# Attention and mixture-of-experts layer: three pieces of TensorE work moved to other places in its program

### What does this kernel compute?

```python
def _L0_cond_ref(x, mask, Wq, Wo):        # B=16, D=256, T=512, 8 heads of 32
    xt = jnp.transpose(x, (0, 2, 1))
    q = xt @ Wq.T
    qh = q.reshape(B, T, NH, dk).transpose(0, 2, 1, 3)
    scores = scale * jnp.einsum('bhqd,bhkd->bhqk', qh, qh)
    logits = (scores * cmask + (1.0 - cmask) * NEG) * rmask
    attn = jax.nn.softmax(logits, axis=-1)
    ctx = jnp.einsum('bhqk,bhkd->bhqd', attn, qh)
    ...
    return jnp.transpose(ctx @ Wo.T, (0, 2, 1))

def _L0_ffn_ref(hidden_states, ...):      # H=512, I_MOE=352, I_SH=1408, E=8, TOP_K=2
    x = hidden_states.reshape(-1, H)      # 4096 tokens
    probs = jax.nn.softmax(x @ W_router.T, axis=-1)
    rw, sel = jax.lax.top_k(probs, TOP_K)
    combine = jnp.zeros((T, E), x.dtype).at[jnp.arange(T)[:, None], sel].add(rw)
    sh = _silu_and_mul(x @ Ws_gate_up, I_SH) @ Ws_down
    shared_out = sh * jax.nn.sigmoid(x @ W_sgate.T)
    gu = jnp.einsum('th,ehi->eti', x, We_gate_up)
    eo = jnp.einsum('eti,eih->eth', _silu_and_mul(gu, I_MOE), We_down)
    return shared_out + jnp.einsum('eth,te->th', eo, combine)

x = x + _L0_ffn_ref(_L0_cond_ref(x, ...), ...)
```

### What was edited?

Four edits, in each half. On TensorE, the first projection of the second batch is issued directly behind the values of the first batch, instead of in step 1. The transposes of the first dispatched rows, and VectorE's low part of them, are placed ahead of the last of the four down products of `pair(0, ...)`, through a function `between`. The transposes of the second dispatched rows stand between the gate and the up products of the first. TensorE reads `begin` from the plan ahead of `pair(0, ...)`, behind a wait for `rt_step`, and reads the count of expert 0 and the first tile of expert 1 ahead of `hidden_transposed(begin)`.

```diff
@@ -624,12 +624,14 @@
                                                     stop=(k == KT - 1))
                         last.then_inc(done, 1)
 
-            def down(which, before, n, l, blk):
+            def down(which, before, n, l, blk, between=None):
                 pieces = [i for i, piece in enumerate(PIECES[which]) if piece[0] == l]
                 if l % NG == 0:
                     pe.wait_ge(dn_lo_ok, 1 + blk + l // NG + 1)
                 pe.wait_ge(hlo_ok, 1 + before + pieces[-1] + 1)
                 for tt in range(TPG):
+                    if tt == TPG - 1 and between is not None:
+                        between()
                     y = l * TPG + tt
                     pe.wait_ge(acc_ok, 1 + YT * n + max(y - 1, 0))
                     o = Y_BANK[y % 2][:, :]
@@ -666,14 +668,12 @@
                         probs_transposed(m, s - 1, 1)
 
                     if at == 1 and ahead_:
-                        if next_bi == 1:
-                            pe.wait_ge(x_in[0], 16 * (half + 1))
-                            pe.wait_ge(v_ok, 1 + 2 * next_b)
                         if next_bi == 2:
                             for g in range(1, NG):
                                 pe.wait_ge(x_in[g], 16 * (half + 1))
                         pe.wait_ge(rr_ok, 1 + UPB * (before_b + 1))
-                        project(next_bi, 0)
+                        if next_bi > 1:
+                            project(next_bi, 0)
                     if at == 2 and ahead_:
                         pe.wait_ge(qT_done, 1 + DC * next_b + 1)
                         project(next_bi, 1)
@@ -725,6 +725,9 @@
                 step_of(0, 0, False, True)
                 for n in range(2):
                     values(half * BH, n, (M_BANK, C_BANK)[n])
+                pe.wait_ge(x_in[0], 16 * (half + 1))
+                pe.wait_ge(v_ok, 1 + 2 * half * BH + 1)
+                project(1, 0)
                 if half > 0:
                     pe.wait_ge(acc_ok, 1 + YT * SPAIRS * half)
                 for s in range(1, GPB):
@@ -769,7 +772,7 @@
                 nc.tensor.matmul(R_BANK[1][:, NT * E:NT * E + E], ones[:, :], ahead[:, NT, :],
                                  start=True, stop=True).then_inc(place_mm, 1)
 
-                def pair(which, blk):
+                def pair(which, blk, between=None):
                     n, before = half * SPAIRS + which, CHT * half + which * len(PIECES[0])
                     for l in range(UNITS):
                         if l % NG == 0:
@@ -783,10 +786,7 @@
                             down(which, before, n, l - 1, blk)
                     if which == 1 and half < HALVES - 1:
                         project(0, 1, C_BANK)
-                    down(which, before, n, UNITS - 1, blk)
-
-                pair(0, half * NBLK)
-
+                    down(which, before, n, UNITS - 1, blk, between)
 
                 def rows_transposed(x):
                     pe.wait_ge(x_ld, 16 * (x + 1))
@@ -795,7 +795,7 @@
                         last = nc.tensor.transpose(ET_BANK[:, k * P:(k + 1) * P], xin[:, k * P:(k + 1) * P], ident[:, :])
                     last.then_inc(tx_done, 1)
 
-                def gate_up_rows(s, j):
+                def gate_up_rows(s, j, between=None):
                     pe.wait_ge(xl_ok, 1 + s + half + 1)
                     for o_bank, off, done, free in ((EG_BANK, 0, eg_done, es_done), (EU_BANK, I, eu_done, em_done)):
                         pe.wait_ge(free, 1 + s)
@@ -805,6 +805,8 @@
                             nc.tensor.matmul(o, xe_hi[:, k, :], gu_lo[j][:, k, w], start=False, stop=False)
                             last = nc.tensor.matmul(o, xe_lo[:, k, :], gu_hi[j][:, k, w], start=False, stop=(k == KT - 1))
                         last.then_inc(done, 1)
+                        if between is not None and o_bank is EG_BANK:
+                            between()
 
                 def hidden_transposed(s):
                     pe.wait_ge(em_done, 1 + s + 1)
@@ -832,20 +834,22 @@
                     hidden_transposed(s)
 
                 blk0 = half * NBLK + 2
+                pe.wait_ge(rt_step, 1 + RT_STEPS * (half + 1))
                 begin = first_tile(pe, 0)
-                rows_transposed(begin + half)
+                pair(0, half * NBLK, lambda: rows_transposed(begin + half))
                 pe.wait_ge(gu_lo_ok, 1 + blk0 + 1)
-                gate_up_rows(begin, 0)
-                rows_transposed(begin + half + 1)
+                gate_up_rows(begin, 0, lambda: rows_transposed(begin + half + 1))
+                count0, after0 = tile_count(pe, 0), first_tile(pe, 1)
                 hidden_transposed(begin)
                 pe.wait_ge(acc_ok, 1 + YT * (SPAIRS * half + 1))
                 pe.sem_inc(passed[0], 1)
 
-                def experts(i, later):
+                def experts(i, later, begin, n, after):
                     for j in range(2):
                         e = 2 * i + j
-                        begin, n = first_tile(pe, e), tile_count(pe, e)
-                        after = first_tile(pe, e + 1)
+                        if e > 0:
+                            begin, n = first_tile(pe, e), tile_count(pe, e)
+                            after = first_tile(pe, e + 1)
                         pe.wait_ge(dn_lo_ok, 1 + blk0 + e + 1)
                         pe.sem_inc(passed[0], 1)
                         with pe.Fori(1, n) as q:
@@ -857,8 +861,8 @@
                             down_before(tile(after, 0), j)
 
                 for i in range(EPAIRS - 1):
-                    experts(i, True)
-                experts(EPAIRS - 1, False)
+                    experts(i, True, begin, count0, after0)
+                experts(EPAIRS - 1, False, begin, count0, after0)
                 pair(1, half * NBLK + E + 2)
 
 
@@ -1172,8 +1176,10 @@
                 nc.vector.tensor_tensor(h_lo[:, l % 2, c, :], hid[:, i % 2, :], h_hi[:, l % 2, c, :].bitcast(F32),
                                         ALU.subtract).then_inc(hlo_ok, 1)
 
-            def accumulate(n, l, finished=None):
+            def accumulate(n, l, finished=None, between=None):
                 for tt in range(TPG):
+                    if tt == TPG - 1 and between is not None:
+                        between()
                     y = l * TPG + tt
                     t = (l % NG) * TPG + tt
                     dve.wait_ge(y_done, 1 + YT * n + y + 1)
@@ -1328,10 +1334,7 @@
                             combine(n, t)
                     if which == 1 and half < HALVES - 1:
                         q_scaled((half + 1) * BH, 0)
-                    accumulate(n, UNITS - 1, finished)
-
-                pair(0, half * NBLK)
-
+                    accumulate(n, UNITS - 1, finished, between)
 
                 def rows_low(x):
                     dve.wait_ge(xh_ok, x + 1)
@@ -1363,7 +1366,7 @@
 
                 blk0 = half * NBLK + 2
                 begin = first_tile(dve, 0)
-                rows_low(begin + half)
+                pair(0, half * NBLK, lambda: rows_low(begin + half))
                 split_dn_low(blk0, 0)
                 hidden_rows(begin)
                 rows_low(begin + half + 1)
```

### Where does the old version spend its time?

One profiled execution on the slowest core, in us unless ns is written; L12 is line 12 of the kernel. 1 busy time (PEld: TensorE's weight loads), 2 busy tenths in 40 slices (PEclk: granted clock), 3 DMA queues, 4 the chain that ended last, 5 costly groups with the idle time before them and its releaser, 6 DMA issues.

```text
span 1991.7 us, 36859 instructions
## 1 busy us (share of the span) xinstructions
PE 1943.9 (98%) x12780; PEld 1523.2 (76%) x12780; DVE 1122.6 (56%) x2309; ACT 923.4 (46%) x2034; POOL 354.1 (18%) x451
## 2 busy tenths in 40 slices
PE   7999999999999999999999999999999999999999
PEld 4666666788879999888766666667888799998887
DVE  5777777533344446534578777875333444564345
ACT  6888888421123334311178888874211233342111
POOL 3222320240000001121322222202300000011121
PEclk9999999999999999999999999999999999999999
DMA  6111201230122345412430000013300233363123
GB/s 186 44 44 53 77 2 33 96 138 30 44 70 89 124 134 193 143 49 63 127 117 7 7 12 7 2 33 111 133 33 29 76 106 135 128 221 98 37 69 127
DMA packets 87498, 160.67 MB, mean 81 GB/s; under 512 B 6713, under 2 KB 38457, under 8 KB 87346
## 3 DMA queue, kind: packets, MB, share of 16 engines
q1 hardware_dynamic: 66434, 86.44, 13.6%
q0 software_dynamic: 20640, 71.71, 10.9%
q10 hardware_dynamic: 272, 0.52, 0.1%
HBM read 101.50 MB, written 57.15 MB: 80 GB/s over the span
## 4 chain that ended last, share of the span: by engine, by line
PE 88%; ACT 6%; issue 3%; DVE 2%; DMA 0%; DVEq 0%; SPq 0%; ACTq 0%
PE bank L570 9%; PE bank L621 8%; PE bank L623 8%; PE bank L622 8%; PE bank L804 5%; PE bank L557 5%; PE bank L806 5%; PE bank L805 5%; PE bank L638 4%; PE bank L587 4%; PE bank L640 4%; PE bank L639 4%; ACT probs L904 3%; PE bank L532 3%; PE bank L823 3%
## 5 line engine op out<-in xcount | busy, mean ns | idle before, releaser
L904 ACT ACTIVATE probs<-lneg,nmax 128x512 f32<-128x512 f32 x512 | 364.6, 719 | 48.3 <-PE bank L570 39.8
L1118 DVE CUSTOM_DVE_ANT_0 lneg<-bank,bias 128x512 f32<-128x512 f32 x512 | 325.4, 685 | 47.7 <-PE bank L557 40.7
L570 PEld LDWEIGHTS bank<-ident,probs 128*128 128x128 f32 x2048 | 220.4, 141 | 101.8 <-issue 53.1
L940 ACT ACTIVATE hid<-bank 128x512 f32<-128x512 f32 x88 | 52.5, 599 | 498.5 <-PE bank L623 486.8
L570 PE MATMUL bank<-ident,probs 128*128 128x128 f32 x2048 | 280.4, 280 | 1.5 <-DVE pT L1126 1.5
L621 PE MATMUL bank<-xt_hi,gu_hi 128*128 128x512 f32 x704 | 278.4, 395 | 0.0
L623 PE MATMUL bank<-xt_hi,gu_lo 128*128 128x512 f32 x704 | 278.2, 395 | 0.0
L622 PE MATMUL bank<-xt_lo,gu_hi 128*128 128x512 f32 x704 | 278.0, 395 | 0.0
L1166 DVE TENSOR_TENSOR hid<-bank,hid 128x512 f32<-128x512 f32 x88 | 60.9, 691 | 309.2 <-PE bank L623 304.9
L804 PE MATMUL bank<-gu_hi,xe_hi 128*128 128x352 f32 x584 | 195.1, 334 | 9.8 <-issue 6.5
L1126 DVE COPY pT<-bank 128x512 f32<-128x512 f32 x256 | 164.5, 684 | 58.6 <-PE bank L570 58.6
(11 more groups left out here) (160 smaller groups left out, 3193.5 us busy)
## 6 DMA issues: line engine op xcount, KB each, us to landing
raw_gu<-in_L_ffn_We_gate_up POOLq DMA_DIRECT2D x28, 704.0 KB, 6.0
xin<-rows SPq DMA_DIRECT2D x75, 256.0 KB, 2.6
rows<-ye SPq DMA_DIRECT2D x73, 256.0 KB, 2.0
rows<-filler SPq DMA_DIRECT2D x7, 1792.0 KB, 8.7
raw_dn<-in_L_ffn_We_down POOLq DMA_DIRECT2D x14, 512.0 KB, 4.5
out<-acc SPq DMA_DIRECT2D x7, 1024.0 KB, 4.4
acc<-in_x SPq DMA_DIRECT2D x6, 1024.0 KB, 8.1
raw_gu<-in_L_ffn_Ws_gate_up SPq DMA_DIRECT2D x8, 768.0 KB, 6.0
```

The source lines that it names most:

```text
L570: last = nc.tensor.transpose(T_BANK[r % 2][:, k * P:(k + 1) * P], probs[:, r, k * P:(k + 1) * P], ident[:, :])
L904: nc.scalar.activation(probs[:, r, :], lneg[:, r, :], ACT.Exp, bias=nmax[:, n:n + 1], scale=-1.0, accum_out=rsum[:, n:n + 1]).then_inc(e_d ...
L1118: nc.vector.tensor_tensor_reduce(out=lneg[:, r, :], in0=S_BANK[r][:, :], in1=bias[:, s % TC, :], scale=-1.0, scalar=BIG, op0=ALU.add, op1= ...
```

### How long did it take before?

| | |
|---|---|
| device time, median of 3 | 1994.87 us (1993.6 to 1996.01) |
| profiled execution: time, span | 1993.49 us, 1991.7 us |
| PE (TensorE matmul) busy | 1943.9 us, 98% |
| DVE (VectorE) busy | 1122.6 us, 56% |
| ACT (ScalarE) busy | 923.4 us, 46% |
| POOL (GpSimd) busy | 354.1 us, 18% |
| chain that ended last | PE 88%, ACT 6%, issue 3%, DVE 2% |
| mean granted TensorE clock | 0.998 |

### What was expected?

The prediction took TensorE, busy 98% of the span, to bound the kernel. Its sum was 1994.9 + 15.3 (wait and read) + 1.5 (low clock) - 7.5 (savings) = 2004 us, range 1999 to 2009.

### What happened to the run time?

New time over old: 1.0046, so close to no change.

| | before | changed |
|---|---|---|
| device time, median | 1994.3 us (1993.56 to 1996.01) | 2003.98 us (2003.47 to 2005.21) |
| ratio | | 1.0046, 95% interval 1.0034 to 1.0057 |
| span of the profiled execution | 1991.7 us | 2002.4 us |
| mean granted TensorE clock | 0.998 | 0.996 |

The account below looks back on a forecast made before the run.

Parts of the forecast that it names:

- The wait: Ahead of the first shared gate-and-up, TensorE waits for all routing steps, until 384.10 instead of starting at 376.96: costs 7.1 us per half.
- The read of the plan behind it: Behind the wait for routing, TensorE's read of the plan costs some 0.5 us, a quarter of a 1.9 us gap.
- The low clock behind the gap: After the new gap ahead of the first shared gate-and-up, a lower TensorE clock may add 1 to 2 us.
- The first rows' transposes: At the first dispatched rows, TensorE's wait for them is saved: 3.1 us in both halves.
- The plan read in a wait: At the first expert's loop, perhaps half of the 1.9 us gaps is saved: 1 in all, 1 more if a slow stretch goes.
- The other side: At the first expert's loop, the second set of transposes no longer hides 0.6 us, which is taken off the saving.
- The projection in the wait for nmax: In attention, the projection moved into the waits for nmax saves 0.5 us in the first half, 2 in the second.
- The strongest way to the other side: At the first shared pieces, ScalarE and VectorE set the pace, the wait is free: 1988 us; faster by over 0.2% had 0.07.

### Why was the prediction right in its sum, and where its terms were off?

The main cause of the slowdown is the wait for the last routing step that TensorE now makes ahead of the first half of the shared expert. Before, it began those products while VectorE was still routing, and read the plan only 200 us later. Nothing gave the lost time back, as TensorE is busy 98% of the span. In the trace the first gate-and-up starts 8.2 and 8.0 us later against the product before it. With only this wait added to the kernel before, the time went from 1994.8 to 2014.4 us; with the wait and its read moved into the last down product of the changed kernel, it was 1983.2 us.

- **The wait** was forecast as 7.1 us per half, by the time between the first gate-and-up and the end of routing. Alone in the kernel before it left a gap of 7.06 in both halves. Right. What the forecast left out is that the plan, from which `begin` is read, is written 2.1 us before the last routing step ends. Its last part, in the kernel before:

```profile
381.84 0.17 DVE L1283 CAST plan<-tiles 1x8 uint16<-1x8 f32 x1
```

That is until 382.01. A wait for the plan alone would still end some 5 us after TensorE began its products at 376.96 (an estimate from these two rows; no run tried it).
- **The read of the plan behind it** was put at 0.5 us, a quarter of another gap. In the first half the last routing step ended at 384.52 and the first product started at 385.52; the gaps were 8.02 and 7.81 us with the read and 7.06 without it, so it took 1.0 and 0.75. Too small by 0.7 us over both halves.
- **The low clock behind the gap** was put at 1 to 2 us in all, and 1.5 in the sum. The granted clock was 0.50 behind both gaps (1.2 GHz, after 8 us of idle), and with the gap filled by products that nobody reads the kernel took 1999.7 instead of 2004.0 us, and the stretch from the first gate-and-up to the first expert tile was shorter by 1.6 and 2.3 us, 3.9 in all. Too small by 2.4. The Trainium skill, "TensorE: Matmul & The Clock Gate", Part 1, says that the default is the throttled state and that activity releases it; the trace agrees, since the filled gap left the clock at 1.00. The Trainium skill, same page, section "Wait — 56ns, not 53.3ns?", has 426.7 ns from one matmul of 512 columns to the next at the low clock; here it was 0.43 us.
- **The first rows' transposes**, ahead of the last down product, were put at 3.1 us in both halves together. With the clock at 1.00 throughout, the stretch that contains them took 200.5 us instead of 202.1 and 202.2, so 3.3 us. Right.
- **The plan read in a wait**, the reads for the first expert's loop moved ahead of `hidden_transposed(begin)`, was put at 1 us for both halves, and 1 more if the slow stretch behind it went. From the first to the second expert tile took 1.2 and 1.3 us less, and the slow stretch behind it in the first half gave 1.6, 4.1 in all. The step that failed was to count only half of the 1.9 us gap ahead of the second tile: it shrank to 0.3. The other side was real: the second rows' transposes no longer cover the wait for `he` (the tile's hidden values, made by VectorE), which rose from 0.26 to 0.69. These are differences of two traces; no run moved the reads alone.
- **The projection in the wait for nmax** (the row maxima that VectorE takes of the scores) was put at 0.5 and 2 us. In the changed kernel it gave nothing in the first half (359.35 against 359.33 us from the first scores to the routing) and 1.95 in the second. Moved alone, it gave 0.35 and 1.95. The mechanism was the one forecast: in the steps behind it ScalarE was busy 2.00 of each 2 us, so that TensorE, freed of a product of 1.7 us, could not get ahead. In the second half the clock was 1.00 instead of 0.55; since the first half, with the clock at 1.00 before and after, gained next to nothing, the second half's gain is put down to the clock.
- **The strongest way to the other side**, that ScalarE and VectorE pace the first pieces anyway and the wait is free, did not happen: with the wait moved away the kernel was 21 us faster. Before, TensorE made the first two pieces, 5.6 us each, without a wait; ScalarE took up the first of them only at 385.56, and TensorE was not through with the second by then.

The sum of 2004 matched so closely because two errors nearly cancel, which is luck; the sign and the main term are not. In the two profiled executions the wait, its read and the low clock cost 20.0 us (16.1 + 3.9) where 16.8 was forecast, and the stretches that became shorter saved 9.7 where 7.5 was. With 0.4 us more ahead of the first products, that is the 10.7 us between the two spans, 1991.7 and 2002.4; the medians lie 9.7 apart. The kernel with the wait moved is 11.5 below before by the medians, 10.5 by the spans.

### What carries over to other kernels?

Before a value is read early on the engine that bounds the kernel, find when it is made and what that engine does until then: here a read moved 200 us ahead cost 8 us twice, and its place right before its first use was free. On TensorE, add the slow stretch behind a new gap to the gap's own length; here it was 3.9 us on 16.1, a quarter more. Before work is moved into a wait, look at the engines in the steps behind it: here ScalarE was full there, and in the first half a product of 1.7 us moved into a wait of 2.85 gave 0.35.

### What was not expected of the hardware?

Behind short gaps the clock was low in some places and executions and not in others. In the profiled kernel before, the clock was 0.50 just behind a 1.94 us gap in the first half, and 1.00 behind a 1.95 us gap at the same place of the second; windows of that kernel:

```profile
588.00:590.00 2.00, 2.00 (x9) 2.00 (x8) 1.47 (x1) 0.46 (x1) 0.00 (x0) 0.50 0.00 0
...
1580.00:1582.00 2.00, 2.00 (x14) 2.00 (x14) 2.00 (x2) 0.56 (x2) 0.00 (x0) 1.00 0.03 9
```

In the first half's attention a 2.85 us gap left it at 1.00 in one execution, and behind a 2.44 us gap in the same code it was 0.50 for some 6 us in that of another kernel (with only the wait for the routing added), which took 2.6 us more up to the routing. With only the projection moved, the clock was low behind both gaps of some 2 us ahead of the second expert tile (2.09 us in the first half, 1.92 in the second). Behind the gaps of 7 to 8 us it was low in both halves. So the price of a gap of 2 to 3 us can't be read from one profile. The times of the kernel before go with its mean granted clock: three executions at 0.998 took 1992.5 to 1993.4 us, fifteen at 0.997 took 1993.8 to 1996.4, and one at 0.996 took 1996.8. The kernel with the wait moved, which has no gap over 1.3 us left behind the first load and a clock of 1.0 in each of its four executions, took 1982.85 to 1983.96. That the gaps make the spread is not shown by this. The Trainium skill, "TensorE: Matmul & The Clock Gate", Part 1, calls the number of slow matmuls at the start of a kernel "run-variable"; here it was slow stretches in the middle of one that varied.
